# One P*V tile at every odd step, expert splits at steps 9, 12 and 15, norm statistics in the last body, and broadcast rows 64 wide, in an attention and expert kernel

### What does this kernel compute?

```python
x = x + xattn(layernorm(x), ctx)          # x 8 x 56 x 256, ctx 8 x 1500 x 64
x = x + ffn(layernorm(x))
# xattn, 16 heads, for each of the 8 batches
q_big = einsum('bshk,hkq->bshq', (hidden_q @ Wq.T).reshape(b, s, H, K), w_kc_q)
kv_rope = kv_c * cos[None] + rotate_half(kv_c) * sin[None]
q_r = einsum('bshq,hqr->bhsr', q_big, W_qr)
k_r = einsum('bld,hdr->bhlr', kv_rope, W_kr)
attn = softmax(einsum('bhsr,bhlr->bhsl', q_r, k_r), axis=-1)
ctx_c = einsum('bhsl,bld->bhsd', attn, kv_rope)
out = einsum('bhsd,hkd->bshk', ctx_c, w_kc_kv).reshape(b, s, H * K) @ Wo.T
# ffn: 1 shared expert and 7 routed ones, top 3 by biased gate probability
output = silu(x @ Ws1) * (x @ Wsg) @ Ws2
for e in range(7):
    output += silu(x @ W1[e]) * (x @ Wg[e]) @ W2[e] * w_e[..., None]
```

### Which lines change?

P*V of one tile is issued at every odd step instead of two tiles at every fourth; the last two tiles of a batch go at steps 1 and 3 of the next body, and the save of the context moves from step 1 to 3. The second and third part of the expert split move from steps 21 and 23 to 12 and 15 (16 and 18 in body 0; body 7 keeps its steps). The norm statistics of tiles 0 and 1 and their square root move from body 6 (steps 1 and 16) to body 7 (steps 1 and 4), and the normalising from step 6 to 8. The products with the identity write 64 equal rows instead of one.

```diff
-NORM_AT = 16
+NORM_AT = 4
 def low_at(c):
-    return (13, 21, 23) if c == 0 else (9, 21, 23) if c < 7 else (9, 12, 14)
+    return (13, 16, 18) if c == 0 else (9, 12, 15) if c < 7 else (9, 12, 14)
 # ScalarE
-                    if k == 1 and not first(n, c):
+                    if k == 3 and not first(n, c):
                         save_ctx(n, c - 1)
-                    if c == 6 and k == NORM_AT:
+                    if c == 7 and k == NORM_AT:
                         norm(0)
 # VectorE
-                    if c == 6 and k == 1:
-                        dve.wait_ge(x1_ready, 2)
-                        norm((0, 1))
                     if c == 7:
-                        if k == 6:
+                        if k == 1:
+                            dve.wait_ge(x1_ready, 2)
+                            norm((0, 1))
+                        if k == 8:
                             normalise((0, 1), 1, xn2)
 # TensorE, m_row
-                            last = nc.tensor.matmul(at[j][64:65, lo - HALF * j:hi - HALF * j], mx16[:, r:r + 1],
+                            last = nc.tensor.matmul(at[j][64:128, lo - HALF * j:hi - HALF * j], mx16[:, r:r + 1].to_broadcast([128, 64]),
                                                     ident16[:, lo - 128 * r:hi - 128 * r], start=True, stop=True)
 # TensorE, body
-                    if k == 1 and not first(n, c):
-                        pv(n, c - 1, KT_N - 2)
-                        pv(n, c - 1, KT_N - 1)
-                    if k % 4 == 1 and k >= 5:
+                    if k in (1, 3) and not first(n, c):
+                        pv(n, c - 1, KT_N - 2 + k // 2)
+                    if k % 2 == 1 and k >= 5:
                         pv(n, c, t - 2)
-                        pv(n, c, t - 1)
```

### Where does the old version spend its time?

One profiled execution on the slowest core, in us unless ns is written; L12 is line 12 of the kernel. 1 busy time (PEld: TensorE's weight loads), 2 busy tenths in 40 slices (PEclk: granted clock), 3 DMA queues, 4 the chain that ended last, 5 costly groups with the idle time before them and its releaser, 6 DMA issues.

```text
span 348.5 us, 7243 instructions
## 1 busy us (share of the span) xinstructions
PE 321.9 (92%) x2789; PEld 194.4 (56%) x2789; DVE 264.5 (76%) x462; ACT 192.0 (55%) x383; POOL 195.3 (56%) x161
## 2 busy tenths in 40 slices
PE   6989999999998998999889899888999998999995
PEld 6867554444443444445335354333345477999995
DVE  1466776797998899599799779969974787564864
ACT  2354665756756757457566565735766534345331
POOL 9314959685995995966898696536555500000000
PEclk9999999999999999999999999989999999999999
DMA  8999529934074164234516506331723400000100
GB/s 241 230 307 347 151 63 238 228 53 149 12 24 124 38 22 88 78 14 16 160 6 22 154 6 22 60 105 7 23 92 13 16 2 1 2 1 2 28 2 26
DMA packets 15090, 27.65 MB, mean 79 GB/s; under 512 B 4070, under 2 KB 10662, under 8 KB 14832
## 3 DMA queue, kind: packets, MB, share of 16 engines
q1 hardware_dynamic: 15056, 27.19, 41.3%
HBM read 17.99 MB, written 0.46 MB: 53 GB/s over the span
## 4 chain that ended last, share of the span: by engine, by line
PE 52%; DVE 27%; DMA 9%; issue 8%; SPq 2%; ACT 1%; DVEq 0%; ACTq 0%
DVE mx_part L722 12%; PE bank L1097 11%; PE bank L1200 8%; DVE G L748 6%; PE bank L1071 6%; PE bank L1214 5%; DMA W<-in_wq 5%; PE bank L1230 5%; PE bank L1232 5%; PE bank L1117 4%; DMA recip<-recip_row 3%; DVE G L755 2%; PE bank L1036 2%; PE bank L1106 2%; DVE W L765 1%
## 5 line engine op out<-in xcount | busy, mean ns | idle before, releaser
L415 POOL TENSOR_TENSOR G<-G 125x448 f32<-125x448 f32 x96 | 121.5, 1289 | 58.9 <-ACT G L612 58.7
L612 ACT ACTIVATE G<-bank 125x448 f32<-125x448 f32 x192 | 100.3, 549 | 74.8 <-PE bank L1232 73.4
L722 DVE TENSOR_REDUCE mx_part<-bank 128x1 f32<-128x500 f32 x168 | 105.3, 670 | 28.3 <-PE bank L1071 28.1
L1097 PE MATMUL bank<-G,V 125*64 125x448 f32 x384 | 81.0, 543 | 0.0
L1071 PE MATMUL bank<-K_both,Q_hi 128*64 128x500 f16 (+1 forms) x315 | 61.0, 381 | 13.9 <-DVE mx_part L722 13.5
L1230 PE MATMUL bank<-Q_hi,K_both 128*64 128x448 f16 (+1 forms) x384 | 69.1, 356 | 1.6 <-ACT G L612 0.5
L1232 PE MATMUL bank<-Q_lo,K_hi 128*64 128x448 f16 (+1 forms) x384 | 68.5, 353 | 0.0
L748 DVE TENSOR_TENSOR G<-G 125x448 f32<-125x448 f32 x64 | 64.0, 1021 | 4.5 <-ACT G L612 4.2
L1071 PEld LDWEIGHTS bank<-K_both,Q_hi 128*64 128x64 f16 (+1 forms) x315 | 18.3, 108 | 45.7 <-DVE mx_part L722 38.4
L1097 PEld LDWEIGHTS bank<-G,V 125*64 125x64 f32 x384 | 26.6, 138 | 27.7 <-issue 18.9
L1200 PE MATMUL bank<-kv,W 128*128 128x224 f16 x384 | 39.3, 259 | 0.0
(11 more groups left out here) (118 smaller groups left out, 345.7 us busy)
## 6 DMA issues: line engine op xcount, KB each, us to landing
G<-in_w_exp SPq DMA_DIRECT2D x8, 768.0 KB, 6.2
V<-roped SPq DMA_DIRECT2D x8, 336.0 KB
W<-in_wq SPq DMA_DIRECT2D x4, 512.0 KB, 16.6
W<-in_wo SPq DMA_DIRECT2D x1, 2048.0 KB, 10.4
kv<-in_ctx SPq DMA_DIRECT2D x1, 1680.0 KB
recip<-recip_row SPq DMA_DIRECT2D x14, 112.0 KB, 7.9
W<-in_kcq SPq DMA_DIRECT2D x1, 1536.0 KB, 13.1
K_hi<-K_both SPq DMA_DIRECT2D x8, 187.5 KB, 6.2
```

Source lines behind the costliest of these rows:

```text
L415: nc.gpsimd.tensor_tensor(to, a, Pr[:, (2 * t + j) % RING, :], ALU.add).then_inc(pool_added, 1)
L612: nc.scalar.activation(Pr[:, k % RING, :], ST[k % 3][0:KP, 0:HALF], ACT.Exp, scale=1.0 / QS)\
L722: nc.vector.tensor_reduce(mx_part[:, r, q:q + 1], MX[(c + i) % 2][:, 0:MXC], X_AXIS, ALU.max).then_inc(mx_read, 1)
L1097: last = nc.tensor.matmul(PV[64 * j:64 * j + 64, 0:HALF], V[c % 2][:, t, :], Pr[:, (2 * t + j) % RING, :], start=(t == 0), stop=(t == KT_N ...
```

### What were the times without the change?

| | |
|---|---|
| median of 3 runs | 350.23 us (349.11 to 351.71) |
| the profiled execution | 350.62 us, span 348.5 us |
| TensorE busy (matmul) | 321.9 us, 92% of the span |
| VectorE | 264.5 us, 76% |
| ScalarE | 192.0 us, 55% |
| GpSimd | 195.3 us, 56% |
| mean granted TensorE clock | 0.995 |

### What was predicted before the run?

TensorE with its queue of products and VectorE, which frees the two PSUM score-chunk buffers, were taken to set the pace together. The sum was 350.2 - 3.5 - 1.5 = 345.2 us, range 340.5 to 350.5.

### Did it help?

The kernel now needs 2.9% more time.

| | before | after |
|---|---|---|
| median, us | 350.97 | 360.44 |
| range and runs | 349.11 to 354.97, 4 runs | 359.9 to 360.97, 4 runs |
| span of the profiled execution | 348.5 us | 357.8 us |
| mean granted clock | 0.995 | 0.995 |

The ratio is 1.0288, with a 95% interval of 1.0234 to 1.0342. For the changed kernel and the last two experiments, runs of the kernel before in a slower state (354.5 us and more) are left out of the ratio, while the other four count runs up to 354.0 us, so ratios of the two groups compare only to about 0.4 points.

The account below looks back on a forecast made before the run.

Parts of the forecast that it names:

- The norm statistics: Start of body 6: moving them to body 7 wins back 2.0 us of TensorE wait and 1.5 us of clock, 3.5 us.
- The 64-wide rows: Products with the identity: they stream the same columns, so they add nothing to the time.
- The splits: Two per body, 0.6 to 0.7 us each: they leave the body's start but are mostly paid back in its middle.
- Single tiles: P*V in single tiles through the body: evens the chunk supply and should shorten VectorE's early gap of 2.17 us.
- The net gain of 0.2 us per body: Net of moved splits and single P*V tiles: 0.2 us won per body, taken as 1.5 us for seven bodies.
- The way to the other side: Mid-body splits paid in full, step 3 tile delays value copy and expert load: 353.7 us; slower by over 1% had chance 0.10.

Follow-up runs that it names:

- the last two experiments: Changed kernel with only the last P*V pair back at step 1: 1.0134; changed kernel with P*V in pairs and body 0's splits at steps 21 and 23: 1.0115.
- the other four: Changed kernel with expert load ahead of value copy: 1.0166; splits at 21 and 23: 0.9993; P*V in pairs: 1.0029. Kernel before with norm statistics moved: 0.9899.

### Why was the prediction wrong?

**The main cause.** Two of the moves cost time, where the forecast had a small gain, and the time won with the norm statistics hid either one that stood alone. Moving VectorE's two expert splits into the middle of the body lets them meet GpSimd's adds (1.6 us instead of 0.7) in front of chunks for which TensorE waits. Moving the last P*V tile to step 3 holds up the DMA queue, and with it the expert weights, ScalarE's exponentials and GpSimd's rotary work; with that tile alone back at step 1 the kernel took 354.6 us. By medians, the kernel with the norm move alone takes 347.95 us. With the single tiles on top (splits late) it takes 351.42, 3.5 us more. With the moved splits on top (P*V in pairs) it takes 353.12, 5.2 us more. With both it takes 360.44, 12.5 us more. So 3.8 us appear only when both parts are there. The 64-wide rows are in the last three of these kernels, so whatever they give is counted in either part.

How large this joint part is stays uncertain, as the times come from different chips and runs. TensorE's waits in the traces agree with it: for maxima and exponentials together it stood 13.7 us with the norm move alone, 18.3 with single tiles, 16.8 with moved splits and 25.3 with both, 3.9 more than the two parts added up. The lengths of the seven bodies do not show it: 198.53, 202.12, 205.60 and 208.80 us, though the traced execution with moved splits was one of the longest of its kernel (354.9 us), with a clock of 0.94 in two bodies. The parts themselves stand on firmer ground: in ratios the single tiles cost 0.9 points and the moved splits 1.3, both more than the intervals of the runs taken together (0.8 and 0.7 points).

**How the two meet, in body 4.** This is the body where the changed kernel loses most beyond the parts. It is split in two stretches, each kernel from one trace: from the row product (the products with the identity) to ScalarE's first high part of the weights, and from there to the next row product.

| kernel | row to weights, us | weights to next row, us | body, us |
|---|---|---|---|
| norm move alone | 174.50 - 162.08 = 12.42 | 189.94 - 174.50 = 15.44 | 27.86 |
| splits moved, P*V in pairs | 180.90 - 168.48 = 12.42 | 196.40 - 180.90 = 15.50 | 27.92 |
| single tiles, splits late | 178.11 - 164.08 = 14.03 | 191.88 - 178.11 = 13.77 | 27.80 |
| changed kernel | 183.92 - 169.82 = 14.10 | 200.18 - 183.92 = 16.26 | 30.36 |

With the last tile at step 3 the weights come 1.6 us later, whatever the splits do. Without the moved splits VectorE catches up in that time, and the second stretch is 1.7 us shorter. With them it has no work to catch up on: it reached its first chunk 5.53 us after the row product instead of 7.50, stood 1.72 us for the weights, and then paid 1.63 + 0.95 = 2.58 us for two splits in the second stretch. TensorE stood 1.54 us for exponentials that ScalarE made late behind the weights, and 1.33 us for the chunk behind the long split. The second stretch is 2.49 us longer than with single tiles and late splits. With P*V in pairs the same splits took 1.62 and 0.68 us and the body was no longer than with the norm move alone, which points to the late weights as the difference here; no run shows it apart.

**The norm statistics, forecast 3.5 us: right.** Moved alone they gave 347.95 us, a ratio of 0.9899 (0.9837 to 0.9962), 3.6 us at 351, with 1.3 to 5.7 us inside the interval. TensorE's wait at the start of body 6 went from 2.84 to 0.73 us, and the tiles behind it ran at full clock.

**The splits, forecast as mostly paid back in the middle: the size was wrong, and so was the sign of the net.** The forecast moved 0.6 to 0.7 us each from one place to another. In the middle a split meets GpSimd's adds. In the changed kernel the 24 splits took 24.9 us instead of 18.5, and the one at step 12 (16 in body 0) took 1.6 us in every body from 0 to 6. It took as long with P*V in pairs, so the price is that of the new place. The price could have been read before: one split near the end of body 6 of the kernel before took 1.62 us where the others there took 0.68. The Trainium skill, SBUF — State Buffer, section Who interferes with whom, says that a VectorE instruction with two SBUF inputs contends with a GpSimd instruction that reads SBUF. By its section SBUF: two separate sides, whichever starts first keeps the shared pair of ports for the whole instruction, and the other fully blocks. The traces agree: the split reads two SBUF tiles and takes up to 1.63 us when it starts beside a running GpSimd instruction, while those that start with GpSimd idle take 0.67 to 0.69 us. The chunk reductions, which read PSUM, keep their mean of 670 ns in both kernels.

**Single tiles, forecast to even the supply of chunks: half right.** VectorE's early gap did shrink from 2.17 to 1.42 us in body 4, and with the splits late the second stretch was 1.7 us shorter. But the first stretch grew by as much.

**The net gain of 0.2 us per body, 1.5 us for seven, was the step that failed.** Instead of a gain, the splits and the single tiles (with the 64-wide rows) lost 12.5 us on top of the norm move (347.95 to 360.44 us). From the first row product to the last, seven bodies took 200.81 us before and 208.80 us after. That is a loss of 8.0 us where 5.0 us were forecast as gained, and the gain at the start of body 6 is already in it. The other 1.3 us by which the trace is longer lie before the first row product. The 64-wide rows, forecast to add nothing, shorten the trace by 0.28 us in body 4.

**The way to the other side was named, but sized too small.** The prediction gave as its rival that the tile at step 3 holds the value copy and the expert load behind it, with 1 us lost per body, 353.7 us. That wait exists: 3.3 us of ScalarE's time in body 4, 18.8 us in all, and TensorE waited 5.2 us for the exponentials, against 0.3 with the norm move alone. With the last pair alone at step 1 the kernel took 354.6 us, a ratio of 1.0134 instead of 1.0288. With the load alone put ahead of the value copy it took 357.5 us. The rival missed that the value copy also holds GpSimd's rotary work, 13.1 us of waits, which pushes that work over VectorE's adds (one of them took 1.86 us in body 4 with the load put ahead). And it took 1 us per body for the splits and the late load together, where the three parts lost 12.5 us over the kernel.

**What stays open.** With P*V in pairs the moved splits cost 3.1 us in body 0 and 2.9 in body 1, and little later. With body 0's splits put back, body 0 fell from 28.95 to 25.78 us, and yet the median stayed at 353.6 us; why was not settled. Neither was the size of the joint part, nor what the single tiles in the middle cost without the tile at step 3. The 64-wide rows were not timed by themselves.

### What carries over to other kernels?

Before an instruction is moved, look at which semaphore its old place released and what stands behind that wait in the same in-order queue: a tile two steps later delayed a copy, a load and three engines. A VectorE instruction with two SBUF inputs is priced by what GpSimd does at the new place, not by its duration at the old one. Where one part of a change wins time, it hides what another part loses, so time each part against the kernel that already has the winning one: against the kernel before (about 351 us) single tiles and moved splits looked harmless at 351.4 and 353.1 us, against the norm move alone they cost 3.5 and 5.2 us, and together 12.5.

### What did the runs show of the hardware that was not expected?

The 64-wide row products overlap the steps around them. From their start to the P*V or third step behind them, with two steps in between, the kernel before took 161.96 - 160.70 = 1.26 us and the changed one 170.80 - 169.82 = 0.98 us. TensorE of the changed kernel:

```profile
169.82 0.39 PE L1084 MATMUL bank<-ident,mx 128*64 128x128 f16 x5
170.02 0.38 PE L1230 MATMUL bank<-Q_hi,K_both 128*64 128x448 f16 x1
170.04 0.33 PE L1084 MATMUL bank<-ident,mx 128*64 128x128 f16 x3
```

The first score product starts before the last row products do. Before, eight row products took 0.48 us before the first score product began. The two spans differ by 0.28 us in this body, seen in one trace of each kernel and not timed alone.

The clock dipped again without the norm statistics. With the expert load put ahead, TensorE stood 2.42 us in body 4, and that body has a granted clock of 0.94; body 6, with a wait of 1.94 us, has it too. The length of a wait does not decide it alone: with the norm move alone TensorE stood 2.58 us in body 2, and that body stayed at 1.00. A share of 0.94 over 29.29 us is 1.8 us of lost clock, or, as an estimate from the share, about 3.5 us at 1.2 instead of 2.4 GHz.
